# GNN stack on one core: x, degrees and norm statistics computed inside earlier stages, end-of-block drains left out, streams of matmuls ahead of stages

## The edit

Every block but the first leaves out the drain of GpSimd at its end. The general path is entered over one branch of all engines (`general()`), where each engine tested the flag in each block before. Matmuls on ones go ahead of several stages on PE. x is loaded during `place_and_count`. The counts go through DRAM into node order during `sum_blocks`, which also computes the statistics of the first norm and the factors from the degrees. Each later norm finds its statistics made in the stage before, bank by bank.

```diff
+WARM_SHORT = 12
+LAST_BANK = 7
...
-                    if Signal.path is None:
+                    if Signal.path != FAST:
...
+        def general():
+
+            taken_here = nc.values_load(flags[0:1, GENERAL:GENERAL + 1], min_val=0, max_val=1)
+            with nc.If(taken_here), path(GENERAL):
+                with nc.Block(no_gpsimd_drain=True) as block:
+                    @block.sync
+                    def _(sp):
...
+                    @block.tensor
+                    def _(pe):
+                        pe.sem_inc(cleared.h, 1)
+                yield
...
             slot = GS[which] * P
-            with nc.Block() as block:
+            with nc.Block(no_gpsimd_drain=True) as block:
                 @on(block.vector)
...
+                        if g == 6 * ROWG:
+                            sp.wait_ge(vec.h, vec.at(1))
+                            sp.dma_start(x_nm[:, 0:NB - 1, :], x[0:(NB - 1) * P, :].rearrange("(b p) f -> p b f", p=P)).then_inc(loaded.h, 16)
...
+                        if i == 4 * ROWG * PG:
+                            dve.wait_ge(tail_zero.h, tail_zero.at(32))
+                            dve.memset(x_nm[:, NB - 1, :], 0.0).then_inc(vec.h, 1)
...
+        def mean_and_variance(dve, b):
+            dve.bn_stats(stats[:, b, :], x_nm[:, b, :]).then_inc(of_block.h, 1)
+
+        def factors_from_degree(dve, done):
+
+            dve.tensor_scalar(degree[:, :], count_nm[:, :], 1.0, None, ALU.add).then_inc(vec.h, 1)
+            dve.tensor_scalar(factors[:, 1, :], count_nm[:, :], 1.0, None, ALU.min)
+            dve.tensor_scalar(factors[:, 0, :], count_nm[:, :], 1.0, None, ALU.max).then_inc(vec.h, 1)
+            dve.wait_ge(vec.h, vec.at(done + 2))
+            dve.reciprocal(factors[:, 0, :], factors[:, 0, :])
+            dve.wait_ge(rooted.h, rooted.at(1))
+            dve.reciprocal(dinv_nm[:, :], root[:, :])
+
+        def count_to_nodes(sp):
+
+            sp.dma_start(cnt_dram.rearrange("(a n) -> a n", a=1), cnt_bc[0:1, :]).then_inc(tabs_out.h, 16)
+
+        def nodes_in(sp):
+            sp.wait_ge(tabs_out.h, tabs_out.at(16))
+            sp.dma_start(count_nm[:, :], cnt_dram.rearrange("(b p) -> p b", p=P)).then_inc(tabs_in.h, 16)
 
         def sum_blocks():
 
...
+                        if r == 2 * LB_IN:
+                            count_to_nodes(sp)
+                        if r == 4 * LB_IN:
+                            nodes_in(sp)
...
+                        if 2 * LB_IN <= r < 2 * LB_IN + NB:
+                            mean_and_variance(dve, r - 2 * LB_IN)
+                        if r >= 2 * LB_IN + NB and r < 2 * LB_IN + 2 * NB:
+                            b = r - 2 * LB_IN - NB
+                            dve.wait_ge(of_block.h, of_block.at(b + 1))
+                            dve.bn_aggr(mv[:, b, :], stats[:, b, :]).then_inc(of_block.h, 1)
...
+                    dve.wait_ge(of_block.h, of_block.at(2 * NB))
+                    dve.tensor_scalar(rstd[:, :], mv[:, :, 1:2].rearrange("p b a -> p (b a)"), EPS, None, ALU.add).then_inc(vec.h, 1)
+                    dve.wait_ge(tabs_in.h, tabs_in.at(16))
+                    factors_from_degree(dve, 2)
+                    dve.wait_ge(rooted.h, rooted.at(2))
+                    dve.reciprocal(rstd[:, :], std[:, :])
...
+                    act.wait_ge(vec.h, vec.at(3))
+                    act.activation(root[:, :], degree[:, :], ACT.Sqrt).then_inc(rooted.h, 1)
+                    act.activation(std[:, :], rstd[:, :], ACT.Sqrt).then_inc(rooted.h, 1)
 
                 @on(block.tensor)
                 def _(pe):
+                    stream_ones(pe, LAST_BANK, WARM_UP)
...
+                stream_ones(pe, LAST_BANK, WARM_SHORT)
                 pe.wait_ge(vec.h, vec.at(1))
                 pe.matmul(acc[0:1, 0:4], ones[:, 0:1], odd[:, :], start=True, stop=True).then_inc(sums.h, 1)
         vec.passed(2)
         sums.passed(1)
 
 
-        with path(GENERAL):
-            with nc.Block() as block:
+        with general():
+            with nc.Block(no_gpsimd_drain=True) as block:
                 @on(block.vector)
                 def _(dve):
...
-        def center(dve):
-
-            for b in range(NB):
+        def statistics(dve, k, w):
+
+            for b in range(4 * k, 4 * k + w // P):
                 ins = dve.bn_stats(stats[:, b, :], x_nm[:, b, :])
-            ins.then_inc(vec.h, 1)
-            dve.wait_ge(vec.h, vec.at(1))
-            for b in range(NB):
+            ins.then_inc(of_block.h, 1)
+
+        def averages(dve, k, w):
+            dve.wait_ge(of_block.h, of_block.at(k + 1))
+            for b in range(4 * k, 4 * k + w // P):
                 ins = dve.bn_aggr(mv[:, b, :], stats[:, b, :])
-            ins.then_inc(vec.h, 1)
-            dve.wait_ge(vec.h, vec.at(2))
-            dve.tensor_scalar(rstd[:, :], mv[:, :, 1:2].rearrange("p b a -> p (b a)"), EPS, None, ALU.add).then_inc(vec.h, 1)
-            dve.wait_ge(rooted.h, rooted.at(1))
-            dve.reciprocal(rstd[:, :], std[:, :]).then_inc(vec.h, 1)
-            dve.wait_ge(vec.h, vec.at(4))
+            return ins
+
+        def center(dve, rooted_before):
+
+            if not rooted_before:
+                averages(dve, *banks()[-1][0::2]).then_inc(vec.h, 1)
+                of_block.passed(BANKS)
+                dve.wait_ge(vec.h, vec.at(1))
+                dve.tensor_scalar(rstd[:, :], mv[:, :, 1:2].rearrange("p b a -> p (b a)"), EPS, None, ALU.add).then_inc(vec.h, 1)
+                dve.wait_ge(rooted.h, rooted.at(1))
+                dve.reciprocal(rstd[:, :], std[:, :]).then_inc(vec.h, 1)
+                dve.wait_ge(vec.h, vec.at(3))
             for b in range(NB):
                 ins = dve.tensor_scalar(n_nm[:, b, :], x_nm[:, b, :], mv[:, b, 0:1], rstd[:, b:b + 1], ALU.subtract, ALU.mult)
                 if b % 4 == 3 or b == NB - 1:
                     ins.then_inc(mean_done.h, 1)
 
-        def norm_passed():
-            vec.passed(4)
-            rooted.passed(1)
+        def norm_passed(rooted_before):
+            if not rooted_before:
+                vec.passed(3)
+                rooted.passed(1)
             mean_done.passed(BANKS)
             turned_out.passed(BANKS)
 
         def norm():
 
-            with nc.Block() as block:
...
+                    if with_norm and not rooted_before:
+                        stream_ones(pe, LAST_BANK, WARM_SHORT)
...
+                        if with_norm:
+                            dve.wait_ge(added.h, added.at(k + 1))
+                            statistics(dve, k, w)
+                            if k > 0:
+                                averages(dve, *banks()[k - 1][0::2])
...
-        with nc.Block() as block:
-            @on(block.sync)
-            def _(sp):
-                sp.wait_ge(vec.h, vec.at(1))
-                sp.dma_start(x_nm[:, 0:NB - 1, :], x[0:(NB - 1) * P, :].rearrange("(b p) f -> p b f", p=P)).then_inc(loaded.h, 16)
-                sp.dma_start(x_nm[0:NLAST, NB - 1, :], x[(NB - 1) * P:N, :]).then_inc(loaded.h, 16)
-                sp.wait_ge(loaded.h, loaded.at(32))
-
-            @on(block.tensor)
-            def _(pe):
-                for b in range(NB):
-                    last = pe.matmul(acc[:, b:b + 1], cnt_bc[0:1, b * P:b * P + P], ones[0:1, 0:1], start=True, stop=True)
-                last.then_inc(sums.h, 1)
-
-            @on(block.vector)
-            def _(dve):
-                dve.memset(x_nm[:, NB - 1, :], 0.0).then_inc(vec.h, 1)
-                dve.wait_ge(sums.h, sums.at(1))
-                dve.tensor_scalar(degree[:, :], acc[:, 0:NB], 1.0, None, ALU.add).then_inc(vec.h, 1)
-                dve.tensor_scalar(factors[:, 1, :], acc[:, 0:NB], 1.0, None, ALU.min)
-                dve.tensor_scalar(factors[:, 0, :], acc[:, 0:NB], 1.0, None, ALU.max).then_inc(vec.h, 1)
-                dve.wait_ge(vec.h, vec.at(3))
-                dve.reciprocal(factors[:, 0, :], factors[:, 0, :]).then_inc(vec.h, 1)
-                dve.wait_ge(rooted.h, rooted.at(1))
-                dve.reciprocal(dinv_nm[:, :], root[:, :])
-
-            @on(block.scalar)
-            def _(act):
-                act.wait_ge(vec.h, vec.at(2))
-                act.activation(root[:, :], degree[:, :], ACT.Sqrt).then_inc(rooted.h, 1)
-        vec.passed(4)
-        loaded.passed(32)
-        rooted.passed(1)
-        sums.passed(1)
...
-        dense([(w_l0[:, 0, :], h_t), (w_l0[:, 1, :], agg_sum)], b_cols[:, 0:1], w2_l0[:, :], 0, True, spread_factors)
+        dense([(w_l0[:, 0, :], h_t), (w_l0[:, 1, :], agg_sum)], b_cols[:, 0:1], w2_l0[:, :], 0, True, spread_factors, True)
...
+                        stream_ones(pe, LAST_BANK, WARM_UP)
...
-            with path(GENERAL):
-                with nc.Block() as block:
+            with general():
+                with nc.Block(no_gpsimd_drain=True) as block:
...
-                    dve.tensor_tensor(xb, xb, acc[:, c:c + w], ALU.add)
```

(112 more changed lines are left out.)

## The program it belongs to

```python
edge_index = jnp.stack([src, dst])
h = relu(layernorm(x)); x = x + L0(h)   # W1 on [h, edge sums by src and by dst], relu, W2
h = relu(layernorm(x)); x = x + L1(h)   # W1 on [h, edge sums by dst], relu, W2
h = relu(layernorm(x)); x = x + L2(h)   # two GCN convolutions, scaled by 1/sqrt(degree)
h = relu(layernorm(x)); x = x + L3(h)   # messages relu([h[src], h[dst], edge] @ w1 + b1) @ w2 + b2,
                                        # their mean by dst, then an update MLP on [h, mean]
```

## Where the time went without the edit

| | |
|---|---|
| time, median of 3 | 1655.63 us (1653.99 to 1656.57) |
| the profiled execution's own time | 1656.59 us |
| its span | 1654.8 us |
| PE busy | 1325.6 us (80%) |
| DVE busy | 843.6 us (51%) |
| ACT busy | 545.1 us (33%) |
| POOL busy | 802.4 us (48%) |
| mean granted clock of TensorE | 0.921 of full |

### Profiler output for the unedited kernel

One profiled execution on the slowest core, in us unless ns is written; L12 is line 12 of the kernel. 1 busy time (PEld: TensorE's weight loads), 2 busy tenths in 40 slices (PEclk: granted clock), 3 DMA queues, 4 the chain that ended last, 5 costly groups with the idle time before them and its releaser, 6 DMA issues. The chain is left out here.

```text
span 1654.8 us, 32952 instructions
## 1 busy us (share of the span) xinstructions
PE 1325.6 (80%) x9720; PEld 944.4 (57%) x9721; DVE 843.6 (51%) x2558; ACT 545.1 (33%) x1393; POOL 802.4 (48%) x844
## 2 busy tenths in 40 slices
PE   5888888888888589757775987398889888889868
PEld 3555545555555488744575955276666666666633
DVE  4778787778777656534434124343434434434321
ACT  6544444444444496012100001232222222222211
POOL 4777777777777400000000000277777777777720
PEclk9999999999999799958788977699999999999957
DMA  7333333333332278561000001465556555555301
GB/s 226 111 103 105 100 106 100 105 103 104 103 105 87 83 237 242 180 41 41 1 1 1 2 1 40 117 157 151 156 157 153 140 141 143 142 139 140 93 18 39
DMA packets 194201, 174.37 MB, mean 105 GB/s; under 512 B 45051, under 2 KB 166771, under 8 KB 193939
## 3 DMA queue, kind: packets, MB, share of 16 engines
q1 hardware_dynamic: 167444, 117.97, 26.8%
q0 software_dynamic: 26624, 54.79, 11.9%
HBM read 134.52 MB, written 38.15 MB: 104 GB/s over the span
## 5 line engine op out<-in xcount | busy, mean ns | idle before, releaser
L1761 POOL DMA_INDIRECT between<-p_table,src_g x416 | 395.8, 951 | 624.0 <-issue 611.8
L349 PE MATMUL acc<-ones_b 128*128 128x512 bf16 x1563 | 412.7, 384 | 31.3 <-PEq L1662 23.8
L718 POOL DMA_INDIRECT rows_by_block<-h_t,mean_bc x312 | 301.0, 965 | 119.6 <-issue 77.0
L867 PE MATMUL acc<-n_nm 128*128 128x384 bf16 (+1 forms) x832 | 140.8, 291 | 89.6 <-DVE n_nm L770 89.1
L349 PEld LDWEIGHTS acc<-ones_b 128*128 128x128 bf16 x1563 | 138.2, 98 | 126.4 <-issue 33.9
L1813 ACT ACTIVATE between<-acc 128x256 f32<-128x256 f32 x208 | 79.9, 384 | 388.4 <-PE acc L1833 380.1
L802 DVE TENSOR_TENSOR between<-between,acc 128x600 f32 x208 | 161.4, 776 | 60.4 <-issue 50.5
L1792 DVE TENSOR_TENSOR between<-acc,between 128x256 f32<-128x256 f32 x208 | 87.9, 422 | 193.1 <-DMA between<-p_table,src_g 146.7
L1858 PE MATMUL acc<-w_msg,between 128*128 128x128 f32 x832 | 185.8, 306 | 0.0
L1844 PEld LDWEIGHTS acc<-between 128*128 128x128 f32 x832 | 129.6, 198 | 96.0 <-issue 76.9
L1844 PE MATMUL acc<-between 128*128 128x24 f32 x832 | 135.4, 244 | 59.5 <-DVE agg_sum L1801 56.5
(11 more groups left out here) (184 smaller groups left out, 1907.5 us busy)
## 6 DMA issues: line engine op xcount, KB each, us to landing
h_t<-rows_by_block SPq DMA_DIRECT2D x73, 387.0 KB, 3.8
between<-in_edge_attr SPq DMA_DIRECT2D x207, 128.0 KB
h_t<-in_edge_attr SPq DMA_DIRECT2D x78, 256.0 KB, 3.1
between<-in_dst SPq DMA_DIRECT2D x51, 288.0 KB
between<-p_table,src_g POOLq DMA_INDIRECT x416
agg_sum<-in_edge_attr SPq DMA_DIRECT2D x25, 256.0 KB
rows_by_block<-h_t,mean_bc POOLq DMA_INDIRECT x312
rows_by_block<-x_nm SPq DMA_DIRECT2D x1, 4644.0 KB, 16.3
```

The lines of the kernel that those rows point to most:

```text
L349: pe.matmul(acc[:, bank * BANK:(bank + 1) * BANK].rearrange("p (a n) -> p a n", n=P), ones_b[:, :], ones_b[:, :].rearrange("p (a n) -> p a ...
L718: pool.indirect_dma_start(rows_by_block, bass.IndirectOffsetOnAxis(ap=place_in_table[:, t:t + 1], axis=0), row_group(g)[:, j, :], None).th ...
L867: pe.matmul(acc[:, to:to + (b1 - b0) * WS].rearrange("p (b w) -> p b w", w=WS)[:, :, 0:W], low_hot[:, h + j, :], wide_hot[:, h + j, b0 * W ...
L1761: pool.indirect_dma_start(got[:, q, j * D:(j + 1) * D], None, p_table, bass.IndirectOffsetOnAxis(ap=src_g[:, n * G + j:n * G + j + 1], axi ...
```

## Timing with the edit

Run time went down by 3.3%.

The changed kernel takes 1601.12 us (median of 4, 1598.83 to 1605.14), the kernel before 1655.46 us (1653.99 to 1656.57). The ratio is 0.9674, its 95% interval 0.9659 to 0.9689: 54.3 us less.

The account below looks back on a forecast made before the run. Between 560 and 1060 us, idle time between serial stages and TensorE's half clock were taken to bound; GpSimd paces the rest. Gains 22 + 36 + 18 less losses 9 and 5 gave 62 us: 1594 us, 8 in 10 within 1574 to 1616.

Parts of the forecast that it names:

- The boundaries: General path passed in one branch, drains left out: 12 us behind the flag, 2 us twice, about 6 us elsewhere; 22 us.
- The stages: Degree stage and statistics before four norms hidden on DVE under PE's work: 38 us, less 2.3 us for a stream.
- The clock: Streams ahead of stages and shorter gaps keep PE at full speed, cold starts of other stages included: 18 us gained.
- The losses: Counts read back in the queue feeding `sum_blocks`, 9 us; wait for factors' store and broadcast in first dense layer, 5 us.
- The way to slower that I named: Queue's stall leaves `sum_blocks` at half clock: some 80 us more, kernel about 1675 us; slower by over 0.2% given 0.03.

## Looking back

### Why the time came out as forecast, and two steps did not

**Main cause.** Work that stood by itself between two barriers, with one engine busy and the rest idle, now runs beside work that another engine or the DMA paces. With this part of the change alone, on the kernel before, the time was 1618.8 us: 36 of the 54 us (29 to 43 us by the interval). The largest piece is the stage that loaded x and derived the degrees, with the statistics of the first norm: 19.6 us from its first matmul at 713.0 us to the first centering (subtracting the mean and scaling) at 732.6 us, all gone. The statistics of three later norms took 6.7 us each on DVE; they moved under the matmuls of the stage before. Those three stages are 4.7, 4.1 and 5.6 us shorter with the moved work alone, and 4.9, 4.0 and 6.2 us in the changed kernel.

**The boundaries: right in sum.** I expected 22 us from passing over the general path in one branch and from the drains left out. With both undone the kernel took 1623.0 us, 22 us more. In parts, I expected 12 us behind the flag, 2 us behind each of the two spreads and 6 us elsewhere. The gap behind the flag fell by 10.3 us, from 14.4 us to 4.1 us; those behind the two spreads fell by some 3 us each, from 4.15 and 3.86 us to 0.94 and 0.93 us; 3.5 us went behind the scatters and 1.5 us behind the gathers. With the drains alone put back the time was 1602.5 us, so the one branch is enough for nearly all of it: nine blocks passed over by each engine cost 10 us more than one jump. The Trainium skill, page "Runtime: NRT & Kernel Launch", section "Instruction fetch mechanics", says that a taken branch beyond the fetched stretch stalls until its target is fetched. The gaps agree with fewer taken branches costing less, but no run here separates the fetch from the test of the flag, or from the drain and the meeting of all engines at the end of each block passed over.

**The stages: right in kind, a little high.** Expected were 36 us, after 2.3 us for the stream ahead of the flag's matmul (measured 2.4). In the traces the parts come to 34.7 us (19.6, 4.9, 4.0 and 6.2) less 2.4 us, so 32 us with the other parts in place. A norm gave less than 6.7 us: behind each last matmul DVE still adds the last two banks and makes their statistics. In dense 1, PE ends at 735.5 us and the next stage begins at 737.7 us; before, the same gap was 0.6 us.

**The clock: wrong.** "Streams ahead of the stages and shorter gaps should keep it at full speed", 18 us; a stream is a series of matmuls on ones that PE runs ahead of a stage so that the stage finds the clock up. The kernel without any of the added streams took 1601.2 us, the same as with them (1601.1 us) to within some 4 us. The traces of these two kernels show what they trade. The streams gave 1.6 and 2.9 us in the matmuls of the two spreads and 3.6 us between the second spread and the fourth centering, and they cost 2.4 us ahead of the flag and 0.4 us in the GCN product. What takes up the remaining 5 us lies ahead of the flag, where runs differ by as much among themselves, and stays open. The half clock in GCN's last stage stayed (0.51 from 931.9 to 949.7 us). I had read that stretch as cold for lack of work before it. But PE streamed and worked from 868 us on at full clock with a little over 2 us of rest, and its clock fell at 932 us in the middle of a busy stage; the streams ahead could not prevent it. What sets off the fall is in the stage itself: about half of its time goes to matmuls that spread a bias from one row. With the biases of this stage and of two more like it taken from tiles of 128 rows, same columns and same sums, their clock was 1.00, 1.00 and, behind a cold start, 0.78, in place of 0.51, 0.69 and 0.50, and the kernel took 1571.0 us, 30 us less. So the gain that I looked for existed, and the change did not touch its cause.

The Trainium skill, page "TensorE: Matmul & The Clock Gate", section "What's actually happening", has the clock follow how busy PE has been, and busy PE at 2.4 GHz. By that rule the mean's projection, where PE was busy 25.5 of 25.5 us, would run at 2.4 GHz; its granted clock was 0.50. The measurement decides: busy time alone does not keep the clock up here.

**The losses: wrong, both nil.** I charged 9 us for reading the counts back, 3200 elements of 4 B, in the queue that feeds `sum_blocks`, at half the price of a store of 6400 such elements (27.5 us). The load was over 4.4 us after its issue, not 14. It did stall the reads behind it: from 598.5 to 600.3 us the DMA engines were busy (0.91) and moved 27 GB/s. But then the rate rose to 306 GB/s, DVE waited 2.1 us once, and the stage took 129.15 us after 128.97 us (126.6 to 129.2 us in the six traces with the load). I had taken the price of a store of such elements for that of a load. The way to slower that I named, half clock for the rest of `sum_blocks` behind this stall, did not come: the stage's clock was 0.98.

I charged 5 us for the factors' store and broadcast in the first dense layer, which I put at 35 us together. The store took 22.1 us and not 27.5 us, and the broadcast's traffic had ended by 734 us, 28.6 us after the store's issue, while PE ended at 735.5 us. What did cost was not in my list: the scatters ended 2.8 us later, with x now loaded among them; in the runs with the change or parts of it they ended 1.0 to 2.8 us later, and that x's load is the reason is argued, not shown.

**The sum.** 22 + 36 + 18 - 9 - 5 = 62 us stood against 54.3 us. The clock term was about 18 us too high and the stages' term some 4 us; the losses were charged about 14 us too high. These errors nearly cancel, so the total is nearer than its parts, and that is luck.

### What to carry to other kernels

Look between barriers for stages in which one engine works alone on data that is ready early, and put that work into a stage that another engine or the DMA paces; it is worth its whole length, less what still hangs behind the last matmul. Pass a path that isn't taken in one branch for all of its blocks. Where the granted clock falls while PE is busy, look at how many rows its matmuls use before adding warm-up work: a bias added from one row held three stages at half clock here, and the same bias from a tile of 128 rows, mostly zeros, gave back 30 us.

### What the hardware showed that was not expected

- TensorE's clock fell or stayed at 0.50 in stages where PE was busy all the time, with about half of that time in matmuls of one row: about 17 us in GCN's last stage, 12 us in the projections, 25.5 us in the mean's projection. Biases from tiles of 128 rows were enough to prevent it, though 127 rows of each tile are zero and add nothing to the sums. The dense layers, in which such a matmul takes 1.05 of 4.3 us, kept 1.00.
- A load of 3200 elements of 4 B from DRAM was over within 4.4 us of its issue and slowed the reads behind it for 1.8 us, which the stage did not feel, where a store of 6400 such elements took 22.1 us.
- A drain of GpSimd at the end of a block that runs cost 3.5 us behind the scatters and nothing that the time shows elsewhere.
